# First expert product turned around with copied weights, and the choice of experts placed earlier

### What does this kernel compute?

```python
x = x + attn_a(layernorm(x))
x = x + ffn(layernorm(x))
x = x + attn_b(layernorm(x))
x = x + ffn(layernorm(x))
# ffn: D = 128, H = 256, N = 8 experts, K = 2, all in float32
scores = einsum('bsd,nd->bsn', x, Wr) + br
w = softmax(scores)
_, idx = top_k(scores + biases_N, 2)
val = take_along_axis(w, idx); val = val / sum(val)
h = einsum('md,ndh->nmh', x, Wl1) + bl1[:, None, :]
a, b = h[..., :H], h[..., H:]
y = einsum('nmh,nhd->nmd', silu(a) * b, Wl2) + bl2[:, None, :]
out = sum over the chosen experts of val * y
```

### What was edited?

The first product is turned around. Its stationary operand is a 128x128 tile of the expert's first weights, and its moving operand the transposed rows, both in fp32, so that four products per block give the hidden layer already transposed. The transposes of the gated result, their copy, the high and low parts of rows and weights and both bias products go. ScalarE and VectorE each copy half of the block's first weights (128x256) to a fixed place two steps ahead. Biases of the first layer are picked per block by VectorE ahead of time and enter in the SiLU and in the gate, those of the second in the copy of the result, which moves from ScalarE to VectorE. The down product comes two steps after the first product instead of three. In the plan of an expert stage ROUTE takes three places instead of five (six operations at a time instead of four), and RANK, SLOTS, SCATTER and WEIGH stand two steps sooner. In attention B the routing of the first batch stands one step sooner. The split of the biases and of the weights in attention A is gone, and SLOTS there takes nine places instead of eight.

```diff
+            (6, 4): [("EXP", 0)], (6, 5): [("RANK", 0)]}
 for _n in range(9):
...
+for _n in range(9):
...
     BESIDE_A.setdefault((6, 7 + _n), []).append(("SLOTS", 0))
 for _n in range(4):
...
-X_BUFS, Y_BUFS = 3, 4
+X_BUFS, HIDDEN_BUFS, Y_BUFS, W_BUFS = 3, 3, 4, 3
+
+UP_TILES = 2 * HID // P
+HALF_TILES = UP_TILES // 2
+UP_BANKS = ((0, 2), (1, 4))
 
 
...
+DOWN_LAG, X_AHEAD = 2, 2
 
 
...
+    for k in range(3):
         beside.setdefault(5 + k, []).append(("ROUTE", d + 1))
     beside[7].append(("EXP", d + 1))
-    beside[10] = [("RANK", d + 1)]
-    beside[11] = [("SLOTS", d + 1)]
-    beside[12] = [("SLOTS", d + 1), ("SCATTER", d + 1)]
-    beside[13] = beside[14] = [("SLOTS", d + 1)]
-    beside[15] = beside[16] = [("WEIGH", d + 1)]
+    beside[8] = [("RANK", d + 1)]
+    beside[9] = [("SLOTS", d + 1)]
+    beside[10] = [("SLOTS", d + 1), ("SCATTER", d + 1)]
+    beside[11] = beside[12] = [("SLOTS", d + 1)]
+    beside[13] = beside[14] = [("WEIGH", d + 1)]
     beside[BLOCKS - 2] = [("LOAD", d + 1)]
     beside[BLOCKS + 3] = [("GATHER", 2 * d), ("GATHER", 2 * d + 1)]
...
-              13: [("NORMALISE", g + 1), ("TURN", g + 1)], 14: [("ROUTER", g + 1), ("ROUTE_ALL", 2)],
-              15: [("EXP", 2), ("RANK", 2), ("SLOTS_ALL", 2), ("SCATTER", 2)],
-              16: [("WEIGH_ALL", 2)], 17: [("NSTATS", g + 2)]}
+              10: [("B_K_MASK", 7)], 11: [("B_V", 3), ("TURN", g), ("ROUTER", g)],
+              12: [("NSTATS", g + 1), ("NORMALISE", g + 1), ("TURN", g + 1)], 13: [("ROUTER", g + 1), ("ROUTE_ALL", 2)],
+              14: [("EXP", 2), ("RANK", 2), ("SLOTS_ALL", 2), ("SCATTER", 2)],
+              15: [("WEIGH_ALL", 2)], 17: [("NSTATS", g + 2)]}
     for t in range(pairs + 5):
         if t < pairs:
...
-        w1_hi = sb("w1_hi", [P, EXPERTS, 2 * HID], F32R)
-        w1_lo = sb("w1_lo", [P, EXPERTS, 2 * HID], F32R)
+        w1_s = sb("w1_s", [P, EXPERTS, 2 * HID])
+        b1_s = sb("b1_s", [P, UP_TILES, EXPERTS])
+        b2_s = sb("b2_s", [P, EXPERTS, DIM])
...
             nc.vector.tensor_copy(packed_s[:, d % 2], packed_f[:]).then_inc(s_experts, 1)
+            yield
+            chain.add(nc.vector.tensor_tensor(of_block[:], ended[:, :, 0:EXPERTS], ended[:, :, 1:EXPERTS + 1], ALU.subtract))
+            yield
+            chain.settle()
+            if d == 0:
+                dve.wait_ge(s_w, W_ALL)
+            chain.add(nc.vector.tensor_tensor(b1_pick[:], of_block[:].unsqueeze(1).to_broadcast(picks_shape),
+                                              b1_s[:].unsqueeze(2).to_broadcast(picks_shape), ALU.mult))
+            yield
+            chain.settle()
+            nc.vector.tensor_reduce(b1_block[:, d % 2], b1_pick[:], AX.X, ALU.add).then_inc(s_b1, 1)
             yield
 
...
-                if n == 2 * (GROUPS + 3) + 1:
-                    sp.wait_ge(s_bias_cut, 1)
-                    for k in range(PARTS):
-                        sp.dma_start(bias_rows[k:k + 1], biases_cut[:, k, :]).then_inc(s_bias, 16)
...
-            def split_biases():
-                pool.wait_ge(s_w, W_ALL)
-                chain.add(nc.gpsimd.tensor_copy(biases_cut[:, 0, :], biases_raw[:]))
-                chain.settle()
-                chain.add(nc.gpsimd.tensor_tensor(biases_rest[:], biases_raw[:], biases_cut[:, 0, :], ALU.subtract))
-                chain.settle()
-                chain.add(nc.gpsimd.tensor_copy(biases_cut[:, 1, :], biases_rest[:]))
-                chain.settle()
-                nc.gpsimd.tensor_tensor(biases_cut[:, 2, :], biases_rest[:], biases_cut[:, 1, :], ALU.subtract)\
-                    .then_inc(s_bias_cut, 1)
...
-                if kind == "S2" and w_piece_at(u, n) is not None:
-                    m = w_piece_at(u, n)
-                    raw, hi, lo = w_piece(m)
-                    pool.wait_ge(s_whi, m + 1)
-                    nc.gpsimd.tensor_tensor(lo, raw, hi.bitcast(F32), ALU.subtract).then_inc(s_wlo, 1)
...
-                    m = w_piece_at(u, n)
-                    if m is not None:
-                        act.wait_ge(s_w1, 16)
-                        raw, hi, _ = w_piece(m)
-                        nc.scalar.copy(hi, raw).then_inc(s_whi, 1)
                 if kind == "MAX":
...
-            def high_rows(k):
+            def rows_copy_t(k):
                 act.wait_ge(s_bt, k + 1)
                 if k >= X_BUFS:
-                    act.wait_ge(s_up, k - X_BUFS + 1)
-                nc.scalar.copy(xh[:, k % X_BUFS, :], ps[:, 3, 0:P]).then_inc(s_hi, 1)
+                    act.wait_ge(s_up_b, k - X_BUFS + 1)
+                nc.scalar.copy(x_t[:, k % X_BUFS, :], ps[:, 3, 0:P]).then_inc(s_bt_c, 1)
+
+            packs = {}
+
+            def place_weights(k):
+                d, i = divmod(k, BLOCKS)
+                if i == 0:
+                    packs[d] = load_experts(act, mybir.EngineType.Activation, d)
+                if k == 0:
+                    act.wait_ge(s_w1, 16)
+                if k >= W_BUFS:
+                    act.wait_ge(s_up_a, k - W_BUFS + 1)
+                nc.scalar.copy(w1_block[:, k % W_BUFS, 0:HID], flat(of_expert(w1_s, packs, k)[:, :, 0:HID])).then_inc(s_w1_a, 1)
 
             def silu(k):
-                act.wait_ge(s_up, k + 1)
+                d, i = divmod(k, BLOCKS)
+                if i == 0:
+                    act.wait_ge(s_b1, d + 1)
+                act.wait_ge(s_up_a, k + 1)
                 if k >= 2:
-                    act.wait_ge(s_gate, k - 1)
-                nc.scalar.activation(silu_s[:, k % 2, :], ps[:, k % 2, 0:HID], ACT.Silu).then_inc(s_silu, 1)
-
-            def hidden_copy(k):
-                act.wait_ge(s_ht, k + 1)
-                if k >= 2:
-                    act.wait_ge(s_down, k - 1)
-                nc.scalar.copy(hidden_t[:, k % 2], ps[:, 4, 0:HID].rearrange("p (f q) -> p f q", f=2))\
-                    .then_inc(s_ht_c, 1)
-
-            def y_copy(k):
-                act.wait_ge(s_down, k + 1)
-                if k >= Y_BUFS:
-                    act.wait_ge(s_y_out[k % Y_BUFS], 16 * (k // Y_BUFS))
-                nc.scalar.copy(y_s[:, k % Y_BUFS, :], ps[:, 5, 0:P]).then_inc(s_y_c, 1)
+                    act.wait_ge(s_gate, HALF_TILES * (k - 1))
+                for f in range(HALF_TILES):
+                    nc.scalar.activation(silu_s[:, k % 2, f, :], ps[:, UP_BANKS[k % 2][0], f * P:(f + 1) * P], ACT.Silu,
+                                         bias=b1_block[:, d % 2, f, i:i + 1]).then_inc(s_silu, 1)
 
             def moe(m):
                 for kind, n in MOE_PLANS[m]:
                     if kind == "FINISH" and n < 2:
                         ctx_finish(n)
                     if kind == "STEP":
-                        for stage, ahead in ((hidden_copy, -HIDDEN_LAG), (silu, 0), (y_copy, -DOWN_LAG), (high_rows, X_AHEAD)):
+                        for stage, ahead in ((silu, 0), (rows_copy_t, X_AHEAD), (place_weights, X_AHEAD)):
                             k = block_at(m, n, ahead)
                             if k is not None:
                                 stage(k)
...
-                    for _ in range((4 if n else 2) if name == kind else 99):
+                    for _ in range((6 if n else 2) if name == kind else 99):
...
 
-            def low_rows(k):
-                dve.wait_ge(s_hi, k + 1)
-                if k >= X_BUFS:
-                    dve.wait_ge(s_up, k - X_BUFS + 1)
-                nc.vector.tensor_tensor(xl[:, k % X_BUFS, :], ps[:, 3, 0:P],
-                                        xh[:, k % X_BUFS, :].bitcast(F32), ALU.subtract).then_inc(s_lo, 1)
+            packs = {}
 
             def gate(k):
-                dve.wait_ge(s_silu, k + 1)
-                if k >= 2:
-                    dve.wait_ge(s_ht, k - 1)
-                nc.vector.tensor_tensor(hidden[:, k % 2, :], ps[:, k % 2, HID:2 * HID], silu_s[:, k % 2, :], ALU.mult)\
-                    .then_inc(s_gate, 1)
+                d, i = divmod(k, BLOCKS)
+                dve.wait_ge(s_up_b, k + 1)
+                if k >= HIDDEN_BUFS:
+                    dve.wait_ge(s_down, k - HIDDEN_BUFS + 1)
+                for f in range(HALF_TILES):
+                    dve.wait_ge(s_silu, HALF_TILES * k + f + 1)
+                    nc.vector.scalar_tensor_tensor(
+                        out=hidden[:, k % HIDDEN_BUFS, f, :], in0=ps[:, UP_BANKS[k % 2][1], f * P:(f + 1) * P],
+                        scalar=b1_block[:, d % 2, HALF_TILES + f, i:i + 1], in1=silu_s[:, k % 2, f, :],
+                        op0=ALU.add, op1=ALU.mult).then_inc(s_gate, 1)
+
+            def results(k):
+
+                dve.wait_ge(s_down, k + 1)
+                if k >= Y_BUFS:
+                    dve.wait_ge(s_y_out[k % Y_BUFS], 16 * (k // Y_BUFS))
+                nc.vector.tensor_tensor(y_s[:, k % Y_BUFS, :], ps[:, 5, 0:P], flat(of_expert(b2_s, packs, k)), ALU.add)\
+                    .then_inc(s_y_c, 1)
+
+            def place_weights(k):
+                d, i = divmod(k, BLOCKS)
+                if i == 0:
```

(162 more changed lines are left out.)

10 lines of the change are left out of this document (removed).

### Where does the old version spend its time?

The page is one execution under the profiler, slowest core; times in us unless marked ns, Lnnn a source line. Parts: engine busy times, 40 slices in busy tenths (PEclk is TensorE's granted clock), DMA queues, the critical chain, the costliest instruction groups (busy, mean ns, idle before and its releaser), DMA issues.

```text
span 712.4 us, 12330 instructions
## 1 busy us (share of the span) xinstructions
PE 552.3 (78%) x3928; PEld 298.5 (42%) x3928; DVE 393.8 (55%) x919; ACT 363.6 (51%) x874; POOL 231.5 (33%) x317
## 2 busy tenths in 40 slices
PE   1788888888979872879987999866964599699920
PEld 1243323323333320147655666423443266466620
DVE  3797888888886971044541256747764255224402
ACT  1557777777776752643642556633430265345510
POOL 1334213213182477012170530530007203526034
PEclk9998999999999997796995999978885599889975
DMA  6435661082120000300123220110001301323112
GB/s 132 128 105 90 172 171 55 2 136 102 49 60 2 4 34 29 85 4 13 31 82 100 64 54 27 42 27 1 2 1 45 100 21 50 116 64 84 56 41 66
DMA packets 59837, 43.54 MB, mean 61 GB/s; under 512 B 7820, under 2 KB 56364, under 8 KB 59764
## 3 DMA queue, kind: packets, MB, share of 16 engines
q1 hardware_dynamic: 55680, 34.36, 19.2%
q0 software_dynamic: 4096, 8.40, 4.1%
HBM read 21.93 MB, written 20.58 MB: 60 GB/s over the span
## 4 chain that ended last, share of the span: by engine, by line
PE 46%; issue 19%; POOL 14%; ACT 8%; DVE 7%; DMA 4%; SPq 2%; POOLq 0%; ACTq 0%; DVEq 0%
PE ps L1770 9%; POOL expert_rows L998 8%; PE ps L1751 6%; ACT probs L1146 6%; PE ps L1952 4%; POOL block_rows L1008 4%; PE ps L1946 3%; PE ps L1966 3%; PE ps L1716 3%; DVE tile_max L1386 3%; PE ps L1943 2%; PE ps L1974 2%; PE ps L1987 2%; PE ps L1978 2%; PE ps L1990 1%
## 5 line engine op out<-in xcount | busy, mean ns | idle before, releaser
L1146 ACT ACTIVATE probs<-ps 128x512 f32<-128x512 f32 (+1 forms) x320 | 155.3, 560 | 80.4 <-PE ps L1751 80.2
L1386 DVE TENSOR_REDUCE tile_max<-ps 128x2 f32<-128x1024 f32 (+1 forms) x144 | 171.7, 1221 | 33.5 <-PE ps L1730 25.4
L1751 PE MATMUL ps<-stacked_k_q 54*128 54x512 bf16 (+3 forms) x384 | 84.8, 343 | 32.7 <-ACT probs L1146 18.3
L1549 DVE TENSOR_TENSOR hidden<-ps,silu 128x256 f32<-128x256 f32 x92 | 39.0, 424 | 117.6 <-ACT silu L1259 117.4
L1008 POOL DMA_INDIRECT block_rows<-expert_results,slot x64 | 60.9, 951 | 104.4 <-DMA expert_results<-y_s 85.6
L998 POOL DMA_INDIRECT expert_rows<-x_normed,slot x64 | 63.0, 985 | 96.0 <-DVE slot L686 51.6
L1770 PE MATMUL ps<-probs,v_ones 128*9 128x512 f32 (+3 forms) x768 | 80.6, 509 | 8.2 <-ACT ctx_s L1154 5.0
L1952 PEld LDWEIGHTS ps<-w_s,hidden_t 128*128 128x128 f32 x368 | 73.3, 204 | 13.4 <-issue 4.9
L971 POOL TENSOR_SCALAR_AFFINE_SELECT probs<-probs 128x512 f32<-128x512 f32 x64 | 40.0, 638 | 118.3 <-ACT probs L1146 118.1
L1716 PE MATMUL ps<-stacked_k_q 51*128 51x512 bf16 (+3 forms) x384 | 68.8, 338 | 11.0 <-DVE tile_max L1386 7.6
L1952 PE MATMUL ps<-w_s,hidden_t 128*128 x368 | 74.5, 289 | 3.4 <-ACT y_s L1272 3.2
(11 more groups left out here) (176 smaller groups left out, 847.0 us busy)
## 6 DMA issues: line engine op xcount, KB each, us to landing
qk_parts<-scratch SPq DMA_DIRECT2D x48, 128.0 KB, 2.4
expert_results<-y_s SPq DMA_DIRECT2D x92, 64.0 KB
expert_rows<-zeros SPq DMA_DIRECT2D x2, 1472.0 KB, 9.6
stacked_k_q<-qk_parts SPq DMA_DIRECT2D x8, 288.0 KB, 9.6
scratch<-in_wl SPq DMA_DIRECT2D x1, 2048.0 KB, 9.7
block_rows<-expert_rows SPq DMA_DIRECT2D x4, 512.0 KB, 6.1
block_rows<-expert_rows SPq DMA_DIRECT2D x4, 448.0 KB, 5.0
stacked_k_q<-qk_parts SPq DMA_DIRECT2D x16, 96.0 KB, 2.6
```

The lines of the kernel that those rows point to most:

```text
L1146: nc.scalar.activation(probs[:, k % PROBS, h, 0:w], ps[:, ring2_bank(entry), 0:w], ACT.Exp, scale=A_SCALE).then_inc(s_ring2_read, 1)
L1386: nc.vector.tensor_reduce(dst, src, AX.X, ALU.max, negate=True).then_inc(s_ring1_read, 1)
L1751: ins = nc.tensor.matmul(ps[:, ring2_bank(entry), at:at + w], k_rows[b][rows, 2 * hg + l, j * P:(j + 1) * P], q_rows[b][rows, c, 2 * hg + ...
```

### What were the times without the change?

| | before |
|---|---|
| median of 3 runs | 713.45 us |
| the profiled execution, its own time | 714.16 us |
| its span in the profile | 712.4 us |
| TensorE, VectorE, ScalarE, GpSimd busy | 78%, 55%, 51%, 33% |
| granted TensorE clock, mean | 0.882 |
| attention A | 0 to about 308 us |
| first expert stage | about 308 to 470 us |
| attention B | about 447 to 559 us |
| second expert stage and the end | about 559 to 712 us |

### What happened to the run time?

New time over old: 0.9211, so faster.

The changed kernel took 658.87 us, the median of 4 runs (651.36 to 660.03), against 712.51 us before in the same comparison. The ratio is 0.9211 with a 95% interval of 0.9126 to 0.9297: faster by 53.6 us, where 36 had been forecast. The profiled execution took 658.32 us. Ratios here are estimated from the single runs, without two slow ones (723 us) of the kernel before on a second chip, and so differ a little from the quotients of the medians.

The account below looks back on a forecast made before the run. Three stretches were taken to set the time: the end of attention A, the block steps (TensorE-limited in second halves) and attention B. Savings of 10 + 15 + 8 + 3 = 36 us gave near 677; predicted 676 us, 654 to 700.

Parts of the forecast that it names:

- Attention A: End of attention A: TensorE waits 12.4 us for score maxima behind GpSimd's splitting work; deleting it, with added work counted, takes 10 us off.
- the earlier choice of experts: First halves of the expert stages: RANK and SCATTER come two steps sooner, about 4 us per stage, 8 us in all.
- the term for attention B: Attention B: the choice one step sooner starts the serial scatter about 3 us earlier, 3 us off.
- The block step: Second halves of both expert stages, where TensorE is the limit: 46 steps at 0.3 us, a little more at lower clock, give 15 us.
- the price of the new step: Block step: 1.05 us for four products, 0.71 for two down products, 0.2 for a transpose, about 1.95 us against 2.25.
- The first halves of the expert stages: Expert stages: TensorE runs dry until scattered rows arrive, 6.30 us idle, so only the earlier choice of experts counts there.
- The way to the other side: Block steps: down product waits for VectorE's queue or weight loads, steps of 2.6 us, 92 steps lose 32 us, 724 us; slower 0.04.

### Why was the prediction right, and where it missed?

The forecast was 676 us, between 654 and 700, and faster by over 2% as the likely case. The kernel took 658.9 us, 17 us less than the forecast and 5 above the low end of the range: the range held by its width. The main cause of the gain is a block step that went from 2.25 to 1.51 us. The forecast had the cause right and its size wrong: it gave this term 15 us, less than half of what was measured. Attention A and the earlier choice of experts came out near their terms, and the term for attention B had the wrong sign.

**The block step, the main cause.** The forecast priced the new step at 1.95 us against 2.25 and gave 15 us for the second halves of the two expert stages, 46 steps. The step measures 1.51 us at the full clock, 0.74 less than before, and 46 x 0.74 us are 34 us. In the profiles the stretches that end with a stage's last block are 31.0 us shorter in all, and 33.3 in a kernel with the new step and the old plans and splitting work. Not all of that is the full-clock step: in the first stage the kernel before took four of its steps at 3.9 us at the lower clock and the changed one two at 2.8, which is about 4 us of it, and new waits for VectorE take some back. That kernel took 676.0 us against 716.3, 40 us less, about three quarters of the whole gain. What the step lost is TensorE work: two transposes of the hidden layer, two bias products and three products of 512 columns, against four of 128 columns with full fp32 operands. That TensorE still sets the steady step was shown by adding four transposes to it: the step went from 1.51 to 1.89 us. Whether the products or their weight loads pace it was not separated; in 12 us of such steps both were busy, 12.00 and 11.72 us.

The step of the prediction that failed is the price of the new step. It took the old step from start to start, but the new one as a sum of durations. A group of four products stands with 1.05 us in the timeline, but the next matmul starts 0.90 us after the group's first. Two down products, priced at 0.71 us, pass in 0.48, and a transpose, put at 0.2, in 0.11. The durations of neighbours overlap: each of the eight instructions of the four products is shown with a median of 275 ns, and they start every 0.90 / 8 = 112 ns. The Trainium skill, TensorE: Matmul & The Clock Gate, section Part 2: What happens when you issue a matmul, says that the drain of one matmul overlaps the fill of the next, so that a lone one costs much more than one in a stream, where each takes about as many cycles as it has columns. The trace agrees in that 275 ns are shown and 112 pass. The Trainium skill, FP8 and Floating Point Precision, section TensorE Precision Notes, gives fp32 four passes through the array; with the two pages together an estimate for a product of 128 columns at 2.4 GHz is 4 x 53 = 213 ns, and the trace has 0.90 / 4 = 225 ns.

**The first halves of the expert stages.** There the scatter of the second batch's rows decides, and the forecast gave the faster step nothing. In the kernel with the new step and the old plans that scatter came 1.3 us earlier in the first stage and 6.1 us in the second. The forecast held in the first stage and missed these 6.1 us in the second.

**Attention A, 10 us.** The forecast said that TensorE waited 12.4 us there for score maxima behind GpSimd's splitting work, and took 10 us off with the added work counted. The first block came 11.8 us earlier. With the splitting put back alone the wait is back with 12.2 us, the first block moves from 296.6 to 312.6 us, and the kernel takes 673.5 us instead of 658.9; by the ratios to the kernel before, 0.936 against 0.918 to 0.921, that is 10 to 13 us. The cause was right and the size near. How near stays uncertain, for the first block of the kernels without the splitting comes anywhere from 288.5 to 296.6 us.

**The earlier choice in the expert stages, 8 us.** With the old places alone the second batches' scatters start 4.9 and 3.6 us later inside the profiles, and 1.9 us are made up behind the first: 6.6 us, near the forecast. The time did not show it (659.4 us, a ratio of 0.920), because attention A ended 7.6 us earlier in that profile, ahead of any difference between the two kernels.

**Attention B, 3 us faster: wrong sign.** From the first gather to the first scatter of the second stage it took 84.5 us before and 89.8 after. With the old places in an otherwise changed kernel it took 86.0 us, and the kernel 647.9 us. The forecast counted one plan step as one step of time. But the statistics of a norm, the norm itself and its transpose then stood in one place, and TensorE waited 7.9 us for normed rows where it waits 2.3 us with the old places. Of the timed 9 to 13 us, as one takes the medians or the ratios, only these 4 are explained by the placement; 8 us of the profile's difference lie in attention A, ahead of the edit, and their cause is open.

**The way to the other side.** The forecast feared that the down product would wait for VectorE, which adds the result bias behind routing and copies, and that every step would grow to 2.6 us. The wait came, 22.7 us in all, in steps of 2.3 us and longer beside routing and combining. But the steady steps kept to 1.51 us, for VectorE was busy only 8.77 of 12 us in a stretch of such steps.

### What carries over to other kernels?

Price a matmul in a dense stream by the distance from its start to the next start, not by its duration; the two differed here by a factor of 2.5 for one instruction (275 and 112 ns). When operations are moved earlier in an in-order plan, ask for each whether its input will be there, since an operation that is early in the plan holds up every later one on its engine. A timed difference of 1% can come from a stretch ahead of the edit: cut both profiles at the same marks and compare the stretches that the edit can reach.

### What did the runs show of the hardware that was not expected?

The granted clock at the end of attention A differed between kernels with the same program up to there: 0.71 and 0.93 from 250 to 285 us, with the first block at 295.9 and 288.5 us. The same changed kernel ran at 648.79 us with a mean granted clock of 0.897 and at 658.3 us with 0.875 on one chip, and what chooses between the two was not found.

After the wait for the second batch's scattered rows in the first expert stage the kernel before took its next four block steps at 3.9 us each instead of 2.25, here the first of them in its timeline of TensorE:

```profile
378.27 0.60 PE L1966 MATMUL ps<-expert_bias_rows,ones 3*128 x1
...
382.18 0.60 PE L1966 MATMUL ps<-expert_bias_rows,ones 3*128 x1
```

in a stretch (376 to 394 us) with a granted clock of 0.50, which is the lower of the two levels, 1.2 GHz. TensorE had stood for 6.3 us ahead of it. The changed kernel took only two steps at 2.8 us in the same place, after a wait of 4.87 us, so it also spent less time at the lower clock. Against their full-clock steps these steps lost about 4 x 1.66 = 6.6 us before and 2 x 1.24 = 2.5 us after; about 4 of the 15.4 us that this stretch gave are that difference. In the second stage the kernel before had two such steps, and the changed one had one.
